# A graph layer with a mixture of experts: slots placed on TensorE, rows gathered and results scattered per expert tile, plain loads for the last sum

**Profile.** How to read it: one execution, slowest core, us unless ns; L and a number is a source line. 1 busy time by engine, 2 the same in 40 slices (tenths; PEclk the granted TensorE clock), 3 DMA queues, 4 the chain that set the end, 5 groups by cost and what they waited for, 6 DMA issues and landing times. The chain is left out here.

```text
span 1045.0 us, 24268 instructions
## 1 busy us (share of the span) xinstructions
PE 878.9 (84%) x5088; PEld 711.2 (68%) x5089; DVE 576.9 (55%) x1836; ACT 683.7 (65%) x1933; POOL 517.3 (49%) x523
## 2 busy tenths in 40 slices
PE   2956688987999989999899987603999999998795
PEld 1745466865788667777677766503999999998452
DVE  5889957996878866766533345640222222221375
ACT  1728479999888888898898846501555555554442
POOL 1547657737777777772777741776100000000773
PEclk9976889999999999999999995556999999999898
DMA  8533223313333333331336759341222222221353
GB/s 265 193 116 102 77 77 96 93 47 102 103 103 105 104 107 103 107 102 32 107 108 206 224 171 322 139 176 61 72 70 70 70 70 70 70 70 56 111 158 105
DMA packets 74846, 118.63 MB, mean 114 GB/s; under 512 B 12837, under 2 KB 54617, under 8 KB 74745
## 3 DMA queue, kind: packets, MB, share of 16 engines
q0 software_dynamic: 23664, 64.65, 20.6%
q1 hardware_dynamic: 39056, 41.09, 12.0%
q10 hardware_dynamic: 12024, 11.76, 3.4%
HBM read 90.53 MB, written 26.92 MB: 112 GB/s over the span
## 5 line engine op out<-in xcount | busy, mean ns | idle before, releaser
L353 POOL DMA_INDIRECT w_all<-h_table,w_all x393 | 388.6, 989 | 177.0 <-issue 109.7
L888 PE MATMUL bank<-w_all,spread 128*128 x1268 | 325.0, 398 | 34.4 <-ACT spread L425 16.2
L888 PEld LDWEIGHTS bank<-w_all,spread 128*128 128x128 f32 x1268 | 236.7, 195 | 99.3 <-issue 70.8
L425 ACT ACTIVATE spread<-spread,w_all 128x128 f32<-128x128 f32 x634 | 274.5, 480 | 0.9 <-ACT spread L422 0.6
L422 ACT ACTIVATE spread<-node_numbers,w_all 128x128 f32 x634 | 216.6, 389 | 62.0 <-PE bank L888 45.9
L614 DVE TENSOR_TENSOR nodes<-nodes,bank 128x256 f32 x317 | 132.1, 417 | 111.2 <-PE bank L888 88.4
L1443 POOL DMA_INDIRECT w_all<-expert_out,fetch_row x50 | 48.3, 966 | 247.9 <-issue 247.3
L1282 ACT COPY w_now<-w_all 128x1024 f32 x64 | 67.0, 1048 | 126.3 <-PE bank L1349 70.0
L1349 PEld LDWEIGHTS bank<-tile_zT,w_now 128*128 128x128 f32 x1024 | 125.4, 193 | 3.2
L1349 PE MATMUL bank<-tile_zT,w_now 128*128 128x128 f32 x1024 | 125.6, 276 | 0.0
L1365 PE MATMUL bank<-w_all,tile_hT 128*128 x512 | 120.9, 379 | 0.0
(11 more groups left out here) (221 smaller groups left out, 976.5 us busy)
## 6 DMA issues: line engine op xcount, KB each, us to landing
w_all<-in_L_ffn_w_dram SPq DMA_DIRECT2D x32, 512.0 KB, 5.8
tile_z<-routed_z SPq DMA_DIRECT2D x64, 128.0 KB, 2.0
expert_out<-tile_y ACTq DMA_DIRECT2D x64, 128.0 KB, 1.7
h_table<-w_all SPq DMA_DIRECT2D x25, 256.0 KB, 2.1
w_all<-h_table,w_all POOLq DMA_INDIRECT x393
out_dram<-w_all SPq DMA_DIRECT2D x24, 128.0 KB
nodes<-in_x_dram SPq DMA_DIRECT2D x4, 640.0 KB, 16.0
routed_z<-zeros SPq DMA_DIRECT2D x17, 128.0 KB, 1.7
```

Source lines behind the costliest of these rows:

```text
L353: G.indirect_dma_start(m.fetched[:, g_all % RING, h, :], None, m.h_table, bass.IndirectOffsetOnAxis(ap=index[:, k % 2, g, h:h + 1], axis=0 ...
L425: A.activation(to(h), to(h), ACT.Relu, scale=field(2, h), bias=field(1, h)).then_inc(s["spread_made"], 1)
L888: last = T.matmul(pair_tile[J % 3], spread[:, J % RSP, h, :], m.fetched[:, bass.ds(at, 1), h, :].rearrange("p a d -> p (a d)"), start=(h = ...
```

**Timings so far.**

| | us |
|---|---|
| time, median of 3 runs (1046.86 to 1049.91) | 1047.18 |
| the profiled execution's own time | 1047.0 |
| its span | 1045.0 |
| VectorE busy from 985 to 1045 us (110 instructions) | 36.52 |
| TensorE busy from 985 to 1045 us (175 instructions) | 44.45 |
| TensorE busy from 680 to 720 us | 0.00 |
| TensorE busy from 800 to 930 us, at a granted clock of 1.00 | 130.00 |

**Task.**

```python
# x: (3125, 256) after the graph part; z = layernorm(x); E = 16 experts, K = 2, F = 512
gate_logits = z @ gate_w + gate_b
topk_vals, topk_idx = jax.lax.top_k(gate_logits, 2)
topk_w = jax.nn.softmax(topk_vals, axis=-1)
h = jax.nn.relu(jnp.einsum('bsh,ehf->bsef', z, w1) + b1)
expert_out = jnp.einsum('bsef,efh->bseh', h, w2) + b2
sel = jnp.take_along_axis(expert_out, topk_idx[:, :, :, None], axis=2)
y = z + jnp.sum(topk_w[..., None] * sel, axis=2)
x = x + layernorm(y) * gamma + beta
```

**Modification.** The three blocks become one, `moe_stage`. The normalised rows are kept on the chip and also stored plainly, tile by tile, into `z_rows` in HBM. For each token's two choices VectorE builds two one-hot sets, one for the row within an expert tile (times a code for the token and the choice), one for the expert tile; 50 matmuls of these add up to a table that says for each slot of each expert tile which token and choice it holds. From that come the index columns `take_i` and `put_i`. For each of the 64 expert tiles GpSimd gathers the rows from `z_rows` (ring of four tiles) and scatters the results into `expert_out`, which now lies in the order of the tokens. So the last sum loads both rows of a token tile with a plain DMA, twelve tiles ahead. The bias b2 is added in the expert stage by VectorE, in the copy out of PSUM, and is no longer a matmul of the last sum. The addition of beta moves from GpSimd to VectorE, one tile at a time. The loops of these stages are unrolled in full.

```diff
@@ moe_stage: SyncE @@
-            sp.dma_start(m.routed[DUMMY:DUMMY + P, :], zeros[:, :]).then_inc(s["pads"], 16)
...
+            for j in range(MT):
+                expert = sp.value_load(expert_i[0:1, j:j + 1], min_val=0, max_val=NE - 1)
+                wait(sp, s["y_ready"], j - 1)
+                sp.dma_start(b2_now[:, j % 2, :], m.b2[bass.ds(expert, 1), :].to_broadcast([P, D])).then_inc(b2_in[j % 2], 16)
...
+            for r in range(ZR):
+                sp.wait_ge(put[r], 16 * (MT // ZR))
...
+            def load(t):
+                n = TAIL if t == NT - 1 else P
+                sp.dma_start(got[0:n, t, :, :], both_out[t * P:t * P + n, :, :]).then_inc(landed[t], 16)
...
+            for t in range(LOADS_AHEAD):
+                load(t)
+            for t in range(NT):
+                n = TAIL if t == NT - 1 else P
+                sp.wait_ge(s["result"], t + 1)
+                sp.dma_start(m.out[t * P:t * P + n, :], co[0:n, t % 4, :]).then_inc(stored[t % 4], 16)
+                if t + LOADS_AHEAD < NT:
+                    load(t + LOADS_AHEAD)
@@ moe_stage: GpSimd (ZR = 4) @@
-                    nc.gpsimd.indirect_dma_start(m.routed, bass.IndirectOffsetOnAxis(ap=row_i[:, t, r:r + 1], axis=0),
-                                                 m.Z[:, t, :], None).then_inc(s["scattered"], 16)
...
+                pool.dma_start(m.z_rows[t * P:(t + 1) * P, :], z_all[:, t, :]).then_inc(s["z_stored"], 16)
+            pool.wait_ge(s["z_stored"], 16 * NT)
+            pool.wait_ge(s["take_ready"], 1)
...
+            def take(j):
+                wait(pool, s["tile_psum"], j - ZR + 1)
+                G.indirect_dma_start(z[:, j % ZR, :], None, m.z_rows,
+                                     bass.IndirectOffsetOnAxis(ap=take_i[:, j:j + 1], axis=0)).then_inc(taken[j % ZR], 16)
...
+            for j in range(MT):
+                if j + ZR - 1 < MT:
+                    take(j + ZR - 1)
+                pool.wait_ge(s["y_ready"], j + 1)
+                G.indirect_dma_start(m.expert_out, bass.IndirectOffsetOnAxis(ap=put_i[:, j:j + 1], axis=0),
+                                     y[:, j % ZR, :], None).then_inc(put[j % ZR], 16)
@@ moe_stage: TensorE @@
+            for t in range(NT):
+                if t % TB == 0:
+                    pe.wait_ge(s["tilehot_ready"], t // TB + 1)
+                for r in range(2):
+                    last = T.matmul(b_slot[:, 0:MT], rowcode[:, t, :, r], tilehot[:, t, :, r], start=(t == 0 and r == 0),
+                                    stop=(t == NT - 1 and r == 1))
+            last.then_inc(s["slots_psum"], 1)
...
+            for j in range(MT):
+                if j + 1 < MT:
+                    hidden(j + 1)
+                if j + 2 < MT:
+                    enter(j + 2)
+                output(j)
...
+            for t in range(NT):
+                if t + 2 < NT:
+                    seed(t + 2)
+                add_up(t)
-                T.matmul(b_sum[k][:, 0:D], mixT[0:NE, k % 2, :], m.b2_rows[0:NE, :], start=False, stop=False)
@@ moe_stage: VectorE @@
+            def row_codes(i):
+                shape = [P, TB, P, 2]
+                codes = token_code[:, 2 * i * TB:2 * (i + 1) * TB].rearrange("p (t r) -> p t r", r=2)
+                c.link(V.tensor_tensor(rowcode[:, batch(i), :, :], iota2[:, 0:P, :].unsqueeze(1).to_broadcast(shape),
+                                       row_h[:, batch(i), :].unsqueeze(2).to_broadcast(shape), ALU.is_equal))
+                V.tensor_tensor(rowcode[:, batch(i), :, :], rowcode[:, batch(i), :, :],
+                                codes.unsqueeze(2).to_broadcast(shape), ALU.mult).then_inc(s["rowcode_ready"], 1)
...
+            for j in range(MT):
+                if j + 2 < MT:
+                    enter(j + 2)
+                t = j - BETA_FIRST
+                if 0 <= t < NT:
+                    V.tensor_tensor(m.Y[:, t, :], m.Y[:, t, :], beta[:, :], ALU.add).then_inc(s["beta_added"], 1)
...
+                V.tensor_tensor(y[:, j % ZR, :], b_y[j % 2][:, 0:D], b2_now[:, j % 2, :], ALU.add).then_inc(s["y_ready"], 1)
```

More of the change, by code:

```diff
@@ L117, in cut @@
         return v
[L120 to L124, removed]
 def wait(eng, sem, value):
@@ L190, in sems @@
         return [self.sem(f"{name}{k}") for k in range(n)]
[L193 to L205, removed]
 LEAD = 6
@@ L271, in edge_stage @@
         rows, weff = ph.sb("pair_rows", [PN, 3, P], I32), ph.sb("mixed_weight", [DC, D])
+        edge_c = ph.sb("edge_constants", [3 * P])
+        ones, center, mask = (edge_c[:, x * P:(x + 1) * P] for x in range(3))
         eps_x, eps_kv = ph.sb("eps_x", [1]), ph.sb("eps_kv", [1])
@@ new lines, with moe_stage @@
+ZR = 4
+BETA_FIRST = 8
+LOADS_AHEAD = 12
+SUMS = 6
+W2_FIRST = 12
+def moe_stage(nc, m):
+    with ExitStack() as ctx:
+        ph = Phase(nc, ctx, "moe")
+        z_all = ph.sb("normed_nodes", [NT, D])
+        staging, work = ph.sb("w1_now", [2 * DC * FF]), ph.sb("tile_work", [(2 * ZR + 6) * D])
+        a = Arena(work, (2 * ZR + 6) * D)
+        z, zT, hT, y = a.cut([ZR, D]), a.cut([2, D]), a.cut([2, FF]), a.cut([ZR, D])
+        w1_now = staging[:, :].rearrange("p (a c f) -> p a c f", a=2, c=DC)
+        gamma, beta = ph.sb("gamma", [D]), ph.sb("beta", [D])
+        b1_cols, b2_now, expert_i = ph.sb("b1_columns", [NE * FC]), ph.sb("b2_now", [2, D]), ph.sb("tile_expert", [MT], I32)
+        take_i, put_i = ph.sb("take_row", [MT], I32), ph.sb("put_row", [MT], I32)
+        share, ex2 = ph.sb("share", [NT, 2]), ph.sb("exp_gap", [NT])
+        st6, mv, eps, crt = ph.sb("rt_stats", [NT, 6]), ph.sb("rt_mean_var", [NT, 2]), ph.sb("rt_eps", [1]), ph.sb("cb_root", [NT])
+        a = Arena(staging, 2 * DC * FF)
+        tilehot = a.cut([NT * MT, 2], BF16).rearrange("p (t q) r -> p t q r", t=NT)
+        gate, gate_b, b1_rows = a.cut([DC, NE]), a.cut([NE]), a.cut([P])
+        a = Arena(work, (2 * ZR + 6) * D)
+        chosen, zT2 = a.cut([NT * 2, NE]).rearrange("p (t r) e -> p t r e", r=2), a.cut([2, D])
+        packed, token_code = a.cut([4 * P], BF16), a.cut([NT * 2], BF16)
+        rstd, shift, root = a.cut([NT]), a.cut([NT]), a.cut([TB])
+        logit, top, top_at, top_f = a.cut([TB, NE]), a.cut([TB, 8]), a.cut([TB, 8], U32), a.cut([TB, 2])
+        both, seen, new = a.cut([TB, NE], BF16), a.cut([NE], BF16), a.cut([NE])
+        rank, rank_i, rank_j, tile_f = a.cut([NT, 2]), a.cut([NT * 2], I32), a.cut([NT * 2], I32), a.cut([NT * 2])
+        row_h, tile_h = a.cut([NT, 2], BF16), a.cut([NT, 2], BF16)
+        n_i, tiles, tile_end, tile_start, over, ex_col = a.cut([NE], I32), a.cut([NE]), a.cut([NE]), a.cut([NE]), a.cut([NE]), a.cut([1])
+        a = Arena(work, (2 * ZR + 6) * D, (ZR + 6) * D)
+        bits, is_far = a.cut([MT], I32), a.cut([MT])
+        a = Arena(m.W2, NE * FC * D, W2_FIRST * FC * D)
+        rowcode = a.cut([NT * P, 2], BF16).rearrange("p (t q) r -> p t q r", t=NT)
+        pick = a.cut([NT * 2, NE])
+        tri_h, ones_h = packed[:, 0:P], packed[:, P:2 * P]
+        iota2 = packed[:, 2 * P:4 * P].rearrange("p (q r) -> p q r", r=2)
+        col = m.C[:, K_COL:K_COL + 1]
+        a = Arena(m.W1, NE * DC * FF)
+        diagonal, cy, co = a.cut([NT, 2 * P]), a.cut([4, D]), a.cut([4, D])
+        got = Arena(m.W2, NE * FC * D).cut([NT, 2, D])
+        names = ("params small w2_in eps_ready var_ready rooted link norm_ready z_ready z_stored zT_psum zT_read logit_psum logit_read "
+                 "both_ready rank_psum seen_ready rowcode_ready b1_psum b1_ready counts expert_column expert_psum experts_ready "
+                 "tilehot_ready slots_psum take_ready put_ready gap_ready gap_exp share_ready "
+                 "tile_psum tile_ready w1_staged hT_psum hT_ready y_psum y_ready beta_added "
+                 "diagonal_ready sum_psum cb_var cb_rooted centred result tail_out")
+        s = {n: ph.sem(n) for n in names.split()}
+        taken, put, b2_in = ph.sems("z_taken", ZR), ph.sems("y_put", ZR), ph.sems("b2_in", 2)
+        landed, stored = ph.sems("sums_landed", NT), ph.sems("out_stored", 4)
+        b_t, b_l, b_r, b_slot, b_b, b_n = m.bank[0:2], m.bank[2], m.bank[3], m.bank[5], m.bank[6], m.bank[7]
+        b_zT, b_hT, b_y, b_sum = m.bank[0:2], m.bank[4:6], m.bank[6:8], m.bank[2:8]
+        both_out = m.expert_out[0:2 * NT * P, :].rearrange("(r n) d -> n r d", r=2)
@@ L969, in _ @@
-            sp.dma_start(m.routed[DUMMY:DUMMY + P, :], zeros[:, :]).then_inc(s["pads"], 16)
[L970 to L976, removed]
+            sp.wait_ge(s["experts_ready"], 1)
@@ L978, in _ @@
+            for t in range(LOADS_AHEAD):
[6 more added lines that the diff above has]
+                    load(t + LOADS_AHEAD)
+            for r in range(4):
+                sp.wait_ge(stored[r], 16 * len(range(r, NT, 4)))
         @block.gpsimd
@@ new lines, in _ @@
+            pool.wait_ge(s["z_stored"], 16 * NT)
+            pool.wait_ge(s["take_ready"], 1)
+            pool.nop(nofuse=True)
+            def take(j):
```

(261 more changed lines are left out.)

507 lines of the change are left out of this document (94 added, 413 removed).

**Estimate beforehand.** The prediction took TensorE to bound the expert stage and GpSimd's gathers the last sum, where VectorE would then set the pace. 1047 less 25, less 15, plus 3 gave about 1010 us, perhaps 4 less: 1006, range 982 to 1030.

**Outcome.** The kernel now needs 1.0% less time.

The changed kernel takes 1036.47 us (median of 4 runs, 1036.09 to 1039.07) against 1047.62 us before in the same comparison (4 runs, 1046.86 to 1049.91): a ratio of 0.9899, 95% interval 0.9883 to 0.9915. It is faster, by about 11 us and not by the 41 us that were forecast. The profiled execution took 1039.07 us, its span is 1036.9 us.

A forecast was written before the change was run, and what follows sets the result against it.

The forecast's parts named there:

- Start to the first expert tile: Before the expert stage: work replacing the scatters takes some 20 us instead of 45, gaining 25; fewer loads may give 4.
- Last sum: Combine stage: with plain loads VectorE sets the pace, about 2.0 us per token tile, 50 us instead of 63, about 15 gained.
- Expert tiles: Expert stage: loop of gather behind waiting scatter takes 7.1 us for two tiles against TensorE's 7.46, just fits; 3 us allowed.
- The way to the slower side: Expert-stage loop: gather beside a scatter lands after 4.6 us, not 2.9; 43 us more, about 1050 us; slower overall 0.09.
- the block changes that go: Between stages: three fewer block changes, named with the gain of about 15 us, without a size of their own.

**Why the prediction was wrong in its size.**

The direction held and the size did not: 1006 us were forecast, with a range of 982 to 1030, and 1036.47 us were measured. The main cause is in the last sum: in the changed kernel TensorE and VectorE wait for each other once per token tile, so the tile takes 2.87 us and the whole stage 76.6 us, against 76.4 before. With TensorE's seed of the sum (the matmul that puts the normalised row into a bank of PSUM, where the sum is built up) one tile ahead instead of two, and nothing else changed, the kernel took 1013.85 us, 22.6 us less. The second cause is the gather in the expert stage, issued too late: one tile more of lead took the kernel to 1020.61 us, 15.9 us less. With both it took 997.56 us, which lies in the range that was forecast.

Point by point:

- **Start to the first expert tile: right in its sum, not in its terms.** The forecast was 25 us less for the scatters that go, and 4 us for a start with fewer loads to wait for. The first transpose came 28.8 us earlier (721.86 to 693.05 us), of which the last count on TensorE came 1.3 us earlier (676.64 to 675.34). Of what takes the scatters' place, the one-hot sets took 7.1 us after that count (10 had been estimated), the slot matmuls 2.85 (5), the index columns 1.8 (2) and the first gather 5.8 us from its issue to the transpose (3). Errors of both signs cancelled, so the hit is partly luck; and in the runs with other edits, whose code is the same up to there, the first transpose lies between 689.0 and 694.1 us.
- **Last sum: the failed step.** The forecast took VectorE's busy time, 1.7 us per token tile, added some waiting to get 2.0, and expected 15 us of gain; the stage gained none (76.4 to 76.6 us). VectorE's time per tile was right: 1.65 us where nothing holds it up. With the seed one tile ahead the stage took 52.9 us, 23.5 less than before, so there was even more to gain than was forecast. What the forecast had wrong is the overlap: the order of the waits lets the sum of one tile and the centring of another hardly overlap. There are six PSUM banks. The seed of tile t+2 goes into the bank of tile t-4, which comes free when that tile is centred; VectorE centres tile t-4 only after the statistics of tile t-1; and these wait for the sum of tile t-1, which TensorE does just before that seed. Two tiles of seed, three of lag in the centring and one being summed use up all six banks. So seed and sum (0.70 and 1.03 us), statistics, aggregate, reciprocal and centring (0.43, 0.18, 0.13 and 0.48 us) follow each other in one line: with overlaps and hand-overs, 2.87 us. The kernel before seeded no tile ahead and had five banks, which left one tile of slack; its pace was set by the gathers, 2 x 1.27 us. The change took that limit away and put a loop of 2.87 us in its place.
- **Expert tiles: the mechanism was right and its size wrong.** The loop was named, a gather behind a scatter that waits for the result, and found to fit, 7.1 us for two tiles against the 7.46 that TensorE needs; 3 us were allowed. The stretch lost 15.8 us (241.3 to 257.1 us). A gather had about 3.3 us (one was issued at 747.48 us and wanted at 750.81, when the matmuls by w1 ended). The 2.9 us that the forecast took for its landing were nearly right as a median, 3.0 us; but the rows that it went by were of gathers with no scatters beside them, 3.3 us at most, and here, after the first four, single ones took up to 4.5 us (4.03 in that case). A median that just fits loses whatever is above it, and what is below wins nothing back. Without the bias loads the kernel took 1029.70 us and the expert tiles 250.0, so the added traffic makes up some 7 of the 15.8 us; with the lead longer by one tile the gathers landed no sooner, and the expert tiles took 242.1 us, 0.8 more than before.
- **What a gather takes to land.** By the Trainium skill (DMA: Bandwidth & Descriptors, on the anatomy of one DMA from GpSimd) one DMA takes about 2.0 us plus bytes / 436e3; an estimate from that for the 128 KB of a gather is 2.3 us. The gathers here took 3.0 us in the median and 5.7 at most, beside scatters and bias loads, so the page's figure is too low for this case and the measurement decides.
- **The end: not in the sum.** One block for three stages keeps all its 85 semaphores to the end, and clearing them one by one takes 6.2 us after the last store, against 1.5 us for 22 before. Cleared as ranges, the kernel took 1030.36 us, 6.1 us less. The forecast counted the block changes that go as a gain (it says three; three blocks made one are two fewer) and did not ask what the one block leaves to its end.
- **The way to the slower side** that the forecast named was the same loop, with 4.6 us to a gather's landing and 43 us of loss. It happened in part: single gathers took over 4 us, the median 3.0.

The terms close the account: against the forecast, 15.2 us of the last sum (15 of gain that did not come and 0.2 of loss), 12.8 of the expert tiles (15.8 less the 3 allowed) and 4.7 of the end are 32.7 us; the forecast missed by 30.5, and the profiled execution is 2.6 us above the median.

**What to carry to other kernels.**

Before taking an engine's busy time as the pace of a pipeline, add up its ring: the tiles that one engine runs ahead, the lag with which the other frees them, and the one in work must come to less than the number of buffers, or the two engines take turns. Here 2, 3 and 1 filled all six banks and a tile took 2.87 us; with 1, 3 and 1 it took 1.65. Running further ahead into a full ring made it slower, not faster. (A seventh bank at the same lead was not run.) A transfer whose lead is hardly more than its median landing time loses every late one, so give it a tile more where the ring allows; here that took no memory at all.

**What the runs showed of the hardware.**

- Two engines that each wait for the other showed up as two gaps that repeat unchanged: 1.31 us on TensorE and 1.14 us on VectorE, tile after tile. The Trainium skill (Perfetto Trace Analysis, on optimization strategy) says that such a repeated gap can mean that there is not enough SBUF or PSUM for the next tile. The trace agrees on the sign, since all six banks were taken; but the order was at fault, for with the same six banks and the seed one tile later the gaps were gone.
- Clearing one semaphore took 0.073 us (85 from 1030.7 to 1036.9 us), and at the end of the kernel all of it counted; as ranges two clears were left, started within 0.1 us, the longer of 0.48 us.
- The median time to landing alone did not tell what a gather costs: with three or four tiles of lead the gathers landed after 3.0 and 3.1 us in the median, while TensorE's matmuls waited for 15 of them in the one case (14.2 us, 7.6 of it for the first tile) and for two in the other (8.0 us, 7.5 of it for the first).
